# One edge column in place of 128 tail columns in the position product, and three PSUM banks for the transposes

**Profile.** How to read it: one execution, slowest core, us unless ns; L and a number is a source line. 1 busy time by engine, 2 the same in 40 slices (tenths; PEclk the granted TensorE clock), 3 DMA queues, 4 the chain that set the end, 5 groups by cost and what they waited for, 6 DMA issues and landing times. The chain is left out here.

```text
span 4912.9 us, 111359 instructions
## 1 busy us (share of the span) xinstructions
PE 4598.8 (94%) x42376; PEld 3086.3 (63%) x42376; DVE 3864.4 (79%) x7469; ACT 3970.4 (81%) x5063; POOL 661.9 (13%) x740
## 2 busy tenths in 40 slices
PE   7789797869999999999999999999999999978996
PEld 4467565536666666666666666666666666656674
DVE  7689654848888888888888888888888888867676
ACT  3377543649999999999999999999999999964542
POOL 3255432520000000000000000000000000002120
PEclk9999898979999999999999999999999999989998
DMA  6787433789999999999999999999999999961112
GB/s 185 206 193 178 109 103 124 237 273 335 359 363 342 360 356 347 345 352 357 351 355 358 340 347 360 348 361 359 357 340 352 359 339 341 338 216 43 43 34 69
DMA packets 521306, 1367.50 MB, mean 278 GB/s; under 512 B 54080, under 2 KB 238528, under 8 KB 515968
## 3 DMA queue, kind: packets, MB, share of 16 engines
q1 hardware_dynamic: 494016, 1320.13, 76.9%
q0 software_dynamic: 18112, 32.56, 2.6%
q10 hardware_dynamic: 8704, 8.39, 0.9%
HBM read 707.53 MB, written 653.33 MB: 277 GB/s over the span
## 5 line engine op out<-in xcount | busy, mean ns | idle before, releaser
L2247 DVE TENSOR_TENSOR f_lo<-f_t_ps,f_hi 128x512 f16<-128x512 f32 x2048 | 1319.6, 686 | 362.2 <-ACT f_hi L2291 308.8
L2297 ACT ACTIVATE f_s<-f_s,f_neg_max 128x1024 f32<-128x1024 f32 x1024 | 1171.8, 1144 | 3.1 <-DVE f_neg_max L2240 2.9
L2189 PE MATMUL f_t_ps<-f_id,f_s 128*128 128x128 f32 x8192 | 1121.9, 280 | 9.4 <-DVE f_lo L2247 9.4
L2285 ACT ACTIVATE f_g<-f_g_ps 128x1024 f32<-128x1024 f32 x1024 | 1051.4, 1027 | 90.9 <-PE f_g_ps L2144 49.9
L2189 PEld LDWEIGHTS f_t_ps<-f_id,f_s 128*128 128x128 f32 x8192 | 871.8, 140 | 377.4 <-issue 296.1
L2291 ACT ACTIVATE f_hi<-f_t_ps 128x1024 f16<-128x1024 f32 x1024 | 1050.6, 1026 | 13.2 <-PE f_t_ps L2189 12.4
L2233 DVE CUSTOM_DVE_ANT_0 f_s<-f_s_ps,f_s,f_run_max 128x1024 f32<-128x1024 f32 x768 | 979.9, 1276 | 32.1 <-issue 18.7
L2201 PE MATMUL f_o_ps<-f_v,f_hi 128*128 128x129 f16 x8192 | 651.2, 221 | 0.4 <-ACT f_hi L2291 0.4
L2137 PE MATMUL f_g_ps<-first_p,first_qv 128*128 128x512 f16 (+1 forms) x2240 | 617.8, 365 | 28.6 <-DMA first_p<-p_tab 20.4
L2171 PE MATMUL f_s_ps<-f_k,f_qc 128*128 128x512 f16 x2048 | 611.8, 380 | 26.5 <-DVE f_run_max L2233 25.7
L2201 PEld LDWEIGHTS f_o_ps<-f_v,f_hi 128*128 128x128 f16 x8192 | 563.8, 98 | 12.1 <-ACT f_hi L2291 0.5
(11 more groups left out here) (230 smaller groups left out, 5819.7 us busy)
## 6 DMA issues: line engine op xcount, KB each, us to landing
f_s<-g_tab SPq DMA_DIRECT2D x1024, 512.0 KB, 6.1
g_tab<-f_g SPq DMA_DIRECT2D x768, 512.0 KB, 4.8
g_tab<-f_g SPq DMA_DIRECT2D x256, 576.0 KB, 4.4
qk_t<-qkv_qk_o SPq DMA_DIRECT2D x32, 512.0 KB
q_tab<-tab_qo SPq DMA_DIRECT2D x16, 1024.0 KB, 5.2
win_q<-qk_t POOLq DMA_DIRECT2D x60, 256.0 KB, 8.3
win_v<-v_strips SPq DMA_DIRECT2D x64, 224.0 KB
v_strips<-qkv_v_o SPq DMA_DIRECT2D x128, 88.0 KB
```

The lines of the kernel that those rows point to most:

```text
L2189: tr = nc.tensor.transpose(t_ps[:, k, :], s_sb[:, n % RING, k * P:(k + 1) * P], id_sb[:])
L2247: nc.vector.tensor_tensor(lo_sb[:, n % 2, ks], t_ps[:, ks], hi_sb[:, n % 2, ks], ALU.subtract).then_inc(lo_half, 1)
L2285: nc.scalar.activation(g_sb[:, c * CH:(c + 1) * CH], g_ps[:], ACT.Copy).then_inc(g_copied, 1)
L2297: nc.scalar.activation(s_sb[:, n % RING], s_sb[:, n % RING], ACT.Exp, bias=neg_max[:, t % 2:t % 2 + 1], scale=sc).then_inc(exped, 1)
```

**Timings so far.**

| | us or as marked |
|---|---|
| median of 3 runs | 4915.91 |
| profiled execution, own time | 4914.82 |
| its span | 4912.9 |
| PE busy | 4598.8 (94%) |
| DVE busy | 3864.4 (79%) |
| ACT busy | 3970.4 (81%) |
| POOL busy | 661.9 (13%) |
| moved by DMA | 1367.50 MB, mean 278 GB/s |
| mean granted TensorE clock | 0.977 |

**Reference program.**

```python
def rel_shift(pos_score):
    B, H, S, _ = pos_score.shape
    padded = jnp.pad(pos_score, ((0, 0), (0, 0), (0, 0), (1, 0)))
    padded = padded.reshape(B, H, S + 1, S)
    return padded[:, :, 1:].reshape(B, H, S, S)
...
content_score = jnp.einsum('bshd,bthd->bhst', q + u_bias, k)
pos_score = jnp.einsum('bshd,thd->bhst', q + v_bias, p)
pos_score = rel_shift(pos_score)
score = (content_score + pos_score) / np.sqrt(D).astype(np.float32)
attn = jax.nn.softmax(score, axis=-1)
ctx = jnp.einsum('bhst,bthd->bshd', attn, v).reshape(B, S, D)
return ctx @ Wout + bout
```

**Change tried.** The rows of the DRAM table become 4097 numbers long, so that a shifted row runs on into the start of the next. Of the 128 tail columns one is left. It is put into a free column of the PSUM bank of the output, copied out by VectorE together with the output of the tile three tiles earlier (the first three by copies of their own), and put by GpSimd behind the position product in SBUF before the last step's write. In the last step of a tile SyncE issues its read ahead of its write, and a tile's first write waits for the last read of the tile four before. The tail's PSUM bank becomes a third bank for the transposes: the halves of successive steps go round three banks, the f16 copy reads both banks of a step in one instruction, in the order in which they lie.

```diff
-    W = seq + P
+    W = seq + 1
+    LEAD = POS // QT
...
-        o_all = m.sb("o_all", [P, 2, VW])
+        o_all = m.sb("o_all", [P, 2, VW + 1])
...
-        tail_ps = m.psum("tail_ps", [P, 512])
-        t_ps = m.psum("t_ps", [P, 8, P])
+        t_ps = m.psum("t_ps", [P, 3, 4 * P])
...
+        def bank_of(n, half):
+            return (2 * n + half) % 3
+        def place_of(n, half):
+            return int(bank_of(n, half) > bank_of(n, 1 - half))
+        def both_banks(n):
+            first, second = sorted((bank_of(n, 0), bank_of(n, 1)))
+            return t_ps[:, first:second + 1:second - first]
...
@ write_g
-                wide = CH + (P if c == QT - 1 else 0)
+                wide = CH + (1 if c == QT - 1 else 0)
                 sp.wait_ge(g_copied, n + 1)
+                if c == QT - 1:
+                    sp.wait_ge(edge_made, t + 1)
                 if n >= 4 * QT:
-                    sp.wait_ge(added, n - 4 * QT + 1)
+                    sp.wait_ge(added, n - 4 * QT + (QT if c == 0 else 1))
...
@ SyncE's loop
             for n in range(N + 3):
+                last = n % QT == QT - 1
+                if n >= 3 and last:
+                    read_pos(n - 3)
                 if n < N:
                     write_g(n)
-                if n >= 3:
+                if n >= 3 and not last:
                     read_pos(n - 3)
...
@ place
                     if c == QT - 1:
-                        high(tail_ps[:, 0:P], seq, W)
+                        if t >= 1:
+                            pe.wait_ge(o_copied, t)
+                        high(o_ps[:, VW:VW + 1], seq, W, fresh=t < LEAD)
...
-                        low(tail_ps[:, 0:P], seq, W, 1)
+                        low(o_ps[:, VW:VW + 1], seq, W, 1)
...
@ turn
-                for k in range(8):
-                    if n >= 1 and k % 4 == 0:
-                        pe.wait_ge(lo_half, 2 * n - 1 + k // 4)
-                    tr = nc.tensor.transpose(t_ps[:, k, :], s_sb[:, n % RING, k * P:(k + 1) * P], id_sb[:])
+                if n >= 1 and bank_of(n - 1, 0) == 2:
+                    pe.wait_ge(hi_made, n)
+                for half in range(2):
+                    if 2 * n + half >= 3:
+                        pe.wait_ge(lo_half, 2 * n + half - 2)
+                    for k in range(4):
+                        first = (4 * half + k) * P
+                        tr = nc.tensor.transpose(t_ps[:, bank_of(n, half), k * P:(k + 1) * P],
+                                                 s_sb[:, n % RING, first:first + P], id_sb[:])
...
@ weigh
-                if c == 0 and t >= 1:
-                    pe.wait_ge(o_copied, t)
+                if c == 0:
+                    pe.wait_ge(o_copied, LEAD + t)
...
@ VectorE
+            def take_first_edge(j):
+                dve.wait_ge(placed, QT * (j + 1))
+                if j >= 2:
+                    dve.wait_ge(edge_made, j - 1)
+                nc.vector.tensor_copy(o_all[:, (j + LEAD) % 2, VW:VW + 1], o_ps[:, VW:VW + 1]).then_inc(o_copied, 1)
             def take_output(t):
                 dve.wait_ge(weighed, QT * (t + 1))
-                nc.vector.tensor_copy(o_all[:, t % 2], o_ps[:, 0:VW]).then_inc(o_copied, 1)
+                dve.wait_ge(edge_made, min(t + LEAD - 1, n_tiles))
+                wide = VW + 1 if t + LEAD < n_tiles else VW
+                nc.vector.tensor_copy(o_all[:, t % 2, 0:wide], o_ps[:, 0:wide]).then_inc(o_copied, 1)
...
@ ScalarE
-                if c == QT - 1:
-                    nc.scalar.activation(g_sb[:, seq:W], tail_ps[:, 0:P], ACT.Copy)
...
-                nc.scalar.activation(hi_sb[:, n % 2], t_ps[:], ACT.Copy).then_inc(hi_made, 1)
+                if n >= 1 and bank_of(n, 0) == 2:
+                    act.wait_ge(lo_half, 2 * n)
+                nc.scalar.activation(hi_sb[:, n % 2].rearrange("p (f k) q -> p f (k q)", f=2), both_banks(n), ACT.Copy
+                                     ).then_inc(hi_made, 1)
...
@ GpSimd
+            def edge(j):
+                pool.wait_ge(o_copied, j + 1)
+                if j >= 1:
+                    pool.wait_ge(g_out[QT - 1], 16 * j)
+                nc.gpsimd.tensor_copy(g_sb[:, seq:W], o_all[:, (j + LEAD) % 2, VW:VW + 1]).then_inc(edge_made, 1)
...
@ two_layers
-    g_tab = scratch("g_tab", (4, P, seq + P))
+    g_tab = scratch("g_tab", (4, P, seq + 1))
```

More of the change, by code:

```diff
@@ L2009, in flash_phase @@
         o_copied, o_step, ctx_made = m.sem("o_copied"), m.sem("o_step"), m.sem("ctx_made")
+        edge_made = m.sem("edge_made")
         stored = [m.sem(f"stored{p}") for p in range(2)]
@@ L2133, in parts, with high @@
                             if x1 > x0]
-                def high(to, lo, hi):
+                def high(to, lo, hi, fresh=True):
                     for q, x0, x1, shift in parts(lo, hi):
                         nc.tensor.matmul(to[:, x0 - lo:x1 - lo], qv_sb[:, g % 2, q], p_sb[:, h % 2, 0, shift + x0:shift + x1],
-                                         start=(x0 == lo), stop=False, skip_group_check=True)
+                                         start=(fresh and x0 == lo), stop=False, skip_group_check=True)
                 def low(to, lo, hi, half):
@@ L2196, in weigh @@
                     pe.wait_ge(v_in[g % 2], 32 * (g // 2 + 1))
-                if c == 0 and t >= 1:
-                    pe.wait_ge(o_copied, t)
+                if c == 0:
+                    pe.wait_ge(o_copied, LEAD + t)
                 pe.wait_ge(hi_made, n + 1)
+                at = [4 * place_of(n, k // 4) + k % 4 for k in range(8)]
                 for k in range(8):
-                    nc.tensor.matmul(o_ps[:, 0:VW], hi_sb[:, n % 2, k, :], v_sb[:, g % 2, c * 8 + k, :],
+                    nc.tensor.matmul(o_ps[:, 0:VW], hi_sb[:, n % 2, at[k], :], v_sb[:, g % 2, c * 8 + k, :],
                                      start=(c == 0 and k == 0), stop=False, skip_group_check=True)
@@ L2204, in weigh @@
                 for k in range(8):
-                    mm = nc.tensor.matmul(o_ps[:, HD:VW], lo_sb[:, n % 2, k, :], v_sb[:, g % 2, c * 8 + k, HD:VW],
+                    mm = nc.tensor.matmul(o_ps[:, HD:VW], lo_sb[:, n % 2, at[k], :], v_sb[:, g % 2, c * 8 + k, HD:VW],
                                           start=False, stop=(c == QT - 1 and k == 7), skip_group_check=True)
@@ L2245, in low_part @@
                 for half in range(2):
-                    ks = slice(half * 4, half * 4 + 4)
-                    nc.vector.tensor_tensor(lo_sb[:, n % 2, ks], t_ps[:, ks], hi_sb[:, n % 2, ks],
-                                            ALU.subtract).then_inc(lo_half, 1)
+                    ks = slice(4 * place_of(n, half), 4 * place_of(n, half) + 4)
+                    nc.vector.tensor_tensor(lo_sb[:, n % 2, ks], t_ps[:, bank_of(n, half)].rearrange("p (k q) -> p k q", q=P),
+                                            hi_sb[:, n % 2, ks], ALU.subtract).then_inc(lo_half, 1)
+            def take_first_edge(j):
[3 more added lines that the diff above has]
+                nc.vector.tensor_copy(o_all[:, (j + LEAD) % 2, VW:VW + 1], o_ps[:, VW:VW + 1]).then_inc(o_copied, 1)
             def take_output(t):
                 dve.wait_ge(weighed, QT * (t + 1))
-                nc.vector.tensor_copy(o_all[:, t % 2], o_ps[:, 0:VW]).then_inc(o_copied, 1)
+                dve.wait_ge(edge_made, min(t + LEAD - 1, n_tiles))
+                wide = VW + 1 if t + LEAD < n_tiles else VW
+                nc.vector.tensor_copy(o_all[:, t % 2, 0:wide], o_ps[:, 0:wide]).then_inc(o_copied, 1)
             def finish(t):
                 par = t % 2
-                dve.wait_ge(o_copied, t + 1)
+                dve.wait_ge(o_copied, LEAD + t + 1)
                 nc.vector.reciprocal(r_sum[:, par:par + 1], o_all[:, par, 2 * HD:VW]).then_inc(o_step, 1)
@@ L2264, in finish @@
                                         ALU.mult, ALU.mult).then_inc(ctx_made, 1)
-            for n in range(1 - AHEAD, N + 2):
+            for n in range(1 - POS, N + 2):
+                if n <= 0 and n % QT == 0:
+                    take_first_edge((n + POS) // QT - 1)
                 if 0 <= n - 1 + AHEAD < N:
@@ L2312, in _ @@
             nc.gpsimd.memset(qh_sb[:, :, seq:seq + 2], 0.0).then_inc(zeros_made, 1)
+            def edge(j):
[3 more added lines that the diff above has]
+                nc.gpsimd.tensor_copy(g_sb[:, seq:W], o_all[:, (j + LEAD) % 2, VW:VW + 1]).then_inc(edge_made, 1)
+            for j in range(LEAD):
+                edge(j)
             for t in range(n_tiles):
                 h, b = head_of(t // tiles)
+                if t + LEAD < n_tiles:
+                    edge(t + LEAD)
                 pool.wait_ge(ctx_made, t + 1)
```

**Predicted.** The prediction took TensorE's own work to bound the attention stage, ScalarE close behind. TensorE's 15 to 25 us and VectorE's 10 us entered a sum of 4916 - 26 = 4890 us, 8 times in 10 between 4850 and 4955.

**Outcome.** New time over old: 1.0106, so slower.

| | before | after |
|---|---|---|
| median of 4 runs | 4915.36 us | 4965.56 us (4961.6 to 4968.95) |
| ratio after to before, 95% interval | | 1.0106 [1.0088, 1.0123] |
| profiled execution, own time / span | 4914.82 / 4912.9 us | 4961.6 / 4959.7 us |
| PE, DVE, ACT busy | 4598.8, 3864.4, 3970.4 us | 4587.8, 3863.6, 3954.8 us |
| moved by DMA | 1367.50 MB, 278 GB/s | 1350.90 MB, 272 GB/s |

What follows compares the result with a forecast made beforehand.

Steps and rivals of the forecast that it cites:

- rows of 16,388 bytes give each write a start off every boundary: Rival: attention-stage writes, half the DMA traffic, take 10% longer; stage DMA-bound, about 3% more, 5010 us; slower overall 0.24.
- The stage is paced by TensorE's own work.: Attention stage, 256 query tiles: TensorE sets the pace, busy 990 of 1000 us, with ScalarE close behind at 961.
- The gain of the tail on TensorE, 15 to 25 us.: Last step of each tile: smaller tail products and no ScalarE tail copy give TensorE back 0.06 to 0.10 us per tile.
- the pool that the prediction drew from, 77 us: Attention stage: each tile loses 0.30 us against four ordinary steps of 3.14 us; 256 tiles make 77 us.
- The single step of 3.58 us: The step with the tail as read from the profile before, against 3.14 us for an ordinary step.
- The gain by VectorE, 10 us.: Content product's wait for late VectorE, some 40 us over the stage: dropping ScalarE's tail copy saves 10 us of it.
- The third PSUM bank relaxes a wait that hardly shows.: Transposes in the attention stage: a third bank eases a wait that hardly shows; no gain in us was given.
- by about a microsecond, with several steps in hand: Last write of each tile: GpSimd's new copy delays it about a microsecond, with several steps in hand; no cost given.

**Why the prediction was wrong: the table's row distance, not the tail, decided.**

The prediction was 4890 us, with 4850 to 4955 as its range and faster as the likelier side; the kernel took 4965.56 us, against 4915.36 before, ratio 1.0106 [1.0088, 1.0123].

**Main cause.** The DRAM table's rows went from 16,896 to 16,388 bytes apart, and its shifted reads from 16,892 to 16,384. At that distance the same 4 KB rows take DMA longer: 47.1 us of engine time per MB against 44.6. DMA had a share of 0.98 already and went to 1.00, while its rate fell from 351 to 340 GB/s. With the rows put back to 4224 numbers and all else of the change kept, the kernel took 4900 us, 65 us less. With the table of 4097 numbers put into the kernel before (its last write cut to one column beyond 4096 and a later condition for a tile's first write with it, all engines' work as it was), that kernel took 4947 us, ratio 1.0056 [1.0039, 1.0073].

**The step that failed.** The sum had no term for DMA: slower transfers were priced at nothing. They stood as a rival, the strongest behind a chance of 0.24 for slower, with the wrong reason, that "rows of 16,388 bytes give each write a start off every boundary". With rows of 4225 numbers in the kernel before, each write starts just so, and the kernel took 4914.68 us, ratio 0.9994 [0.9983, 1.0006]. That the stage would run out of DMA time was right in that rival; its mechanism was not, and its 5010 us, 94 above 4916, was 50 above. The Trainium skill, "DMA: Bandwidth & Descriptors", section "How a descriptor splits into AXI transactions", says that a descriptor which doesn't start on a 256-byte boundary fetches bytes that it doesn't use. Here the reads, 16,892 bytes apart, started off such a boundary before too, and moving the writes off it added nothing measurable to rows of 4 KB.

**"The stage is paced by TensorE's own work."** Right for the kernel before by its busy time, 990 of 1000 us, and the step that hid the danger. The prediction read DMA's share of 0.98 and kept it for the rival. By these shares DMA was as near to being the limit as TensorE, and slower transfers reached TensorE at once: transfers land later, VectorE's add waits for the read, the content product waits for the add. That product's idle time behind VectorE went from 25.7 to 89.1 us; with rows of 4224 in the changed kernel it was 37.0.

**The gain of the tail on TensorE, 15 to 25 us.** Borne out at its low end. Measured from one block of transposes to the next in the traces, over steps 60 to 960, the step with the tail took 3.26 us before (median) and the step with the edge column 3.20 us in every kernel with the change; the others took 3.15 us. That is 0.06 us of a tile, 16 us in all. But the pool that the prediction drew from, 77 us, was not the tail's: the tail's own excess was 0.11 us of a tile, some 28 us, and the rest was waiting. The single step of 3.58 us that it read holds 0.26 us in which TensorE waited for VectorE, and VectorE for a read to land, in the kernel before:

```profile
2606.09 1.23 DVE L2233 CUSTOM_DVE_ANT_0 f_s<-f_s_ps,f_s 128x1024 f32<-128x1024 f32 x1 [0.33 <-DMA f_s<-g_tab]
...
2607.38 0.11 PEld L2171 LDWEIGHTS f_s_ps<-f_k,f_qc 128*128 128x128 f16 x2 [0.26 <-DVE f_run_max L2233]
```

**The gain by VectorE, 10 us.** Not borne out. With rows of 4224, TensorE's idle time behind VectorE was 37.0 us with the late last write and 45.3 us with the early one, against 25.7 us before; it should have fallen. So the total looks better than the terms were. With rows of 4224 the changed kernel is 16 us below the 4916 us beside it (ratio 0.9957, an interval of 13 to 29 us), near the 26 us forecast, but with the last write early and the queue in its old order, and the tail gone all the same, it took 4914 us, ratio 0.9993 [0.9981, 1.0006]: no gain. The gain in time came only together with the late write and the new order of the queue, to which the prediction gave no term.

**"The third PSUM bank relaxes a wait that hardly shows."** Held. With two banks the changed kernel took 4972 us, ratio 1.0097 [1.0078, 1.0116], which overlaps the change's.

**The last write delayed "by about a microsecond, with several steps in hand".** The delay was about right: the queue waited 98.4 us in 1000 for the edge column, 1.3 us a tile. The room wasn't. In hand were two steps, 6.3 us, between a write and the read that waits for it, and the write's landing went from 4.8 to 6.0 us, 6.7 for the last. With the last write early and in its old order, and rows of 4097 kept, the kernel took 4934 us: 31 of the 65 us. But the same edit at rows of 4224 made it 14 us slower, 4914 against 4900. So the late write and its order are no cost by themselves; with them the distance costs 65 us, and 20 us without them. The queue's wait for its own writes doesn't show this: it went from 28.5 to 269.4 us per 1000 with the change, but it was 165.0 us in the kernel that took 4900.

**What isn't settled.** Why 16,384 bytes, give or take a few. It isn't reads exactly 16,384 bytes apart: rows of 4098 numbers, with reads 16,388 bytes apart, took 4988 us. It isn't any power of two: reads 32,768 bytes apart took 4919 us in the kernel before and 4909 in the changed one, no slower than rows of 4224 by more than 9 us. In all the kernels that lost time by the distance the reads of a tile's fourth step also run past the end of their row; in the kernel before, the 4 KB packets slowed down as much in the part of a tile in which hardly any such read is under way (from 172.5 to 181.8 ns on average), but no run has the distance without the run-on. The Trainium skill, "DMA: Bandwidth & Descriptors", section "Latency and other measured facts", reports for copies between HBM tensors, in rows of 16 KiB, 207 GB/s when the rows lie 512 KiB apart, 164 at 2 MiB and 103 at 4 MiB, where a pad of 192 bytes doesn't help and one of 4 KiB brings 214. It infers, as not verified, that the parallel streams of the partitions meet in the same memory channels. Here, at a far smaller distance, pads of 4 bytes on the reads and 8 on the writes beyond 16,384 didn't help, and some 500 bytes did. Where in memory the rows meet no run here shows.

**What to carry to other kernels.**

When the DMA share of a stage is near 1, put a price on where the rows of every DRAM table lie, before the engines' work: a new row length is a change of its own, and one run with that number alone tells what it costs. Fewer bytes are no promise of less DMA time; the engine time per MB (the DMA share times the 16 engines' time, over the MB moved) shows it: here it rose from 44.6 to 47.1 us. A read that waits for a write two steps back has only those steps for the landing: compare the landing time with them. What an order of the queue is worth depends on how fast its transfers land: here one order cost 31 us where transfers took 47.1 us per MB and gained 14 us where they took 45.0, so try it at both. And before a step's length is put down to one of its parts, look in the same rows for a wait that has another reason.

**What the runs showed of the hardware.**

- Transfers of 128 rows of 4 KB between SBUF and DRAM, reads and writes at once, made up most of a queue whose packets took 44.3 to 45.2 us of DMA engine time per MB with rows 16,892 to 16,900 or 32,768 to 32,772 bytes apart, and 46.1 to 47.2 us with rows 16,384 to 16,392 bytes apart. The kernel before took 4947 us with such rows against 4915, the changed one 4966 against 4900.
- Starts of writes that move 4 bytes off a boundary with each row cost nothing that shows: 4914.68 us against 4916.37 for the same kernel with rows of 4224 numbers, run beside it.
- A product of one column took TensorE 0.17 us in the trace, one of 128 columns 0.22 us. A step with the products of one column took 3.20 us, with those of 128 columns 3.26, and without either 3.15.
